# Splits finished in PSUM, finer loads, and the linear-attention context built as (keys × tokens) × value weights

## What was changed

The value projection `v1` of the second attention goes. `kctx` multiplies the transposed tokens of a batch by the exponentials (128 x 512, two token tiles summed), ScalarE copies it out, and `ctx` multiplies it by the value weights, with a contraction over 128 features instead of 256 tokens. The context is loaded a second time, tokens on the partitions, into the old place of `v1`.

The residuals of the three-way splits stay in the PSUM bank instead of going to the SBUF tiles `kr` and `qr`. The first layer norm's application `xn0` goes from VectorE to ScalarE, as scale and shift; clearing the rest of `qst` goes from GpSimd to ScalarE, and ScalarE issues two of the `qst` DMAs. The loads of the second attention's weights, the experts and the last feed-forward are split in pieces with finer waits. All five step lists are new.

```diff
 PE_ORDER = """
...
+kproj.0@0 kproj.1@1 k1.0@2 tp.0.0@3 qproj.0@4 k1.4@5 ktp.0@6 k1.6@7 k1.2@0 tp.0.1@3 k1.1@2 k1.3@1 kproj.2@6 S.0@4
+S.1@3 qproj.1@2 ktp.1@4 k1.5@3 tp.0.2@4 vproj.1@6 ktp.2@0 qproj.2@4 ktp.3@1 S.2@2 S.3@0 vproj.0@6 ktp.4@5 S.4@2 S.5@0
...
+ntp.1.1@1 proj.1@7 etp.3.0@2 etp.3.1@1 ntp.2.1@4 ob.3.0@5 ob.3.1@2 oa.3.1@3 oa.3.0@6 ntp.2.0@1 proj.2@4 tp.3.0@0
+ntp.3.1@1 ntp.3.0@2 ffn.0@3 proj.3@5 tp.3.1@6 ffn.1@0 tp.3.2@1 ffn.2@7 tp.3.3@2 ffn.3@3
 """
 DVE_ORDER = """
...
-hid.3.5 cm.3.1 x3.0 z.1.1 qvar.2 x2.3 on.1.0 z.2.1 on.1.1 qvar.3 z.2.0 x4.0 z.3.1 z.3.0 x3.1 on.2.1 on.2.0 on.3.1
-on.3.0 x3.2 x4.1 x3.3 x4.2 x4.3
...
+on.0.1 z.2.1 z.2.0 x2.3 on.0.0 on.1.1 on.1.0 qvar.3 z.3.1 z.3.0 on.2.1 on.2.0 x3.0 on.3.1 on.3.0 x3.1 x3.2 x4.0 x3.3
+x4.1 x4.2 x4.3
 """
 ACT_ORDER = """
...
+ldx.0 ldcols.0 ldid.0 warm ldx.1 kh.0 ldx.2 kh.1 ldrows.0 xn0.0 xT.0.0 kexp.0 qh.0 tg kEn.0 xn0.1 qst.0.1 qst.0.2 msr
...
@@ loads
-            "ldl1": [("l1", l1_in[:, :, :], A["l1"])],
...
+            "ldl1": [("w1q", l1_in[:, 0, :], A["l1"][:, 0]), ("w1o", l1_in[:, 3, :], A["l1"][:, 3]),
+                     ("lng", l1_in[:, 1, :], A["l1"][:, 1]), ("lnqb", l1_in[:, 2, :], A["l1"][:, 2])],
...
+            "ldct": [(f"ct{h}", ctx_tok[:, half_tiles(h), :], A["ctx"][:, half_tiles(h)]) for h in range(2)],
@@ ScalarE
+            def msr():
+                act.wait_ge(*done_at("msz"))
+                rest = qst[:, :, :].bitcast(F32)[:, :, S // 2:N // 2]
+                end(nc.scalar.copy(rest, zero_col[:, :].unsqueeze(2).to_broadcast([P, SLOTS, (N - S) // 2])), "msr")
...
+            def xn0(n):
+                act.wait_ge(*done_at("pw", 0, n))
+                loaded(act, f"x{n}")
+                for t in range(chunk_tiles(n).start, chunk_tiles(n).stop):
+                    last = nc.scalar.activation(xn[:, t, :], x[:, t, :], ACT.Identity, bias=shift[:, t:t + 1], scale=rstd[:, t:t + 1])
+                end(last, "xn0")
...
-            def v1e(u):
-                evac(v1[:, u, :], bank_of("v1", u)[:, :], "v1", u)
+            def kc(b):
+                if b >= 2:
+                    act.wait_ge(*filled_at("ctx", b - 2))
+                evac(kctx[:, b % 2, :], bank_of("kctx", b)[:, :], "kctx", b)
@@ VectorE (qs in the same way)
-                drain(nc.vector.scalar_tensor_tensor(kr[:, cols], bank_of("kproj", n)[:, 0:cols.stop - cols.start], bk_col,
-                                                     kparts[:, 0, cols], ALU.add, ALU.subtract), "kproj", n)
-                dve.wait_ge(*drained_at("kproj", n))
-                end(nc.vector.tensor_copy(kparts[:, 1, cols], kr[:, cols]), "ks1")
+                bank = bank_of("kproj", n)[:, 0:cols.stop - cols.start]
+                link(nc.vector.scalar_tensor_tensor(bank, bank, bk_col, kparts[:, 0, cols], ALU.add, ALU.subtract))
+                end(nc.vector.tensor_copy(kparts[:, 1, cols], bank), "ks1")
                 dve.wait_ge(*done_at("ks1", n))
-                end(nc.vector.tensor_tensor(kparts[:, 2, cols], kr[:, cols], kparts[:, 1, cols], ALU.subtract), "ks2")
+                drain(nc.vector.tensor_tensor(kparts[:, 2, cols], bank, kparts[:, 1, cols], ALU.subtract), "kproj", n)
@@ TensorE
-            def v1_(u):
-                loaded(pe, "w1v", f"ctx{chunk_of(u // C)}")
-                bank = take_bank(pe, "v1", u)
-                fill(mm(bank[:, :], ctxT[:, u * P:(u + 1) * P], w1kv[:, I1:2 * I1], start=True, stop=True), "v1", u)
-
...
+            def kctx_(b):
+                loaded(pe, f"ct{b // 2}")
                 for c in range(PR):
                     pe.wait_ge(*drained_at("ktp", 2 * c + b // 2))
+                bank = take_bank(pe, "kctx", b)
                 for k in range(C):
-                    pe.wait_ge(*drained_at("v1", b * C + k))
+                    t = b * C + k
+                    last = mm(bank[:, :], ctx_tok[:, t, :], kEn[:, t, :], start=(k == 0), stop=(k == C - 1))
+                fill(last, "kctx", b)
+
+            def ctx_(b):
+                loaded(pe, "w1v")
+                pe.wait_ge(*drained_at("kctx", b))
                 bank = take_bank(pe, "ctx", b)
                 for c in range(PR):
-                    for k in range(C):
-                        t = b * C + k
-                        for par in range(2):
-                            of_head = slice(c * P + D1 * par, c * P + D1 * (par + 1))
-                            last = mm(bank[D1 * par:D1 * (par + 1), c * D1:(c + 1) * D1], kEn[:, t, of_head],
-                                      v1[:, t, of_head], start=(k == 0), stop=(k == C - 1))
+                    for par in range(2):
+                        of_head = slice(c * P + D1 * par, c * P + D1 * (par + 1))
+                        last = mm(bank[D1 * par:D1 * (par + 1), c * D1:(c + 1) * D1], kctx[:, b % 2, of_head],
+                                  w1kv[:, I1 + of_head.start:I1 + of_head.stop], start=True, stop=True)
                 fill(last, "ctx", b)
```

More of the change, by code:

```diff
@@ L64 @@
[L64 to L68, removed]
@@ new lines @@
+ctx.0@0 kctx.2@3 kctx.3@5 mtp.1@7 kctx.1@0 T.0@6 T.1@2 ctx.1@3 T.2@1 T.3@7 S.16@4 S.17@0 ctx.2@6 ctx.3@2 T.4@3 T.5@5
+S.18@1 S.19@4 S.20@7 S.21@0 V.0@2 T.6@3 T.7@5 S.22@6 S.23@1 T.8@2 T.9@4 S.24@3 S.25@7 V.1@5 S.26@0 S.27@2 mtp.2@6
+S.28@4 S.29@1 T.10@5 T.11@3 T.12@6 T.13@7 T.14@0 T.15@2 V.2@5 S.30@4 S.31@3 S.32@6 S.33@1 T.16@7 T.17@0 S.34@2 S.35@5
+V.3@4 S.36@3 S.37@7 mtp.3@6 fa12@0 otp.0.1@1 wqt@4 S.38@2 S.39@6 S.40@5 S.41@0 T.18@3 T.19@7 S.42@4 S.43@2 gram0@6
+mtp.4@3 T.20@5 T.21@7 S.44@0 S.45@6 S.46@4 S.47@3 V.4@2 S.48@5 S.49@0 T.22@7 T.23@6 S.50@4 S.51@3 mtp.5@5 otp.0.0@7
@@ new lines @@
+T.24@6 T.25@0 T.26@5 T.27@4 T.28@2 T.29@3 T.30@6 T.31@1 atp.0@7 V.5@0 V.6@5 T.32@4 T.33@7 T.34@2 T.35@3 aproj.0@6
+T.36@1 T.37@0 T.38@5 T.39@4 S.52@7 S.53@2 V.7@3 V.8@6 otp.1.0@7 S.54@2 S.55@3 otp.1.1@1 tp.1.0@0 T.40@5 T.41@2 mtp.6@4
+logit.0@3 gu.0.0@0 gu.0.1@6 atp.1@5 T.42@1 T.43@7 T.44@4 T.45@3 T.46@2 T.47@5 V.9@1 V.10@7 T.48@0 T.49@1 S.56@4 S.57@3
+T.50@6 T.51@2 T.52@5 T.53@4 T.54@0 T.55@1 S.58@3 S.59@6 V.11@2 V.12@7 S.60@3 S.61@6 S.62@5 S.63@4 aproj.1@0 gu.0.2@1
+otp.2.0@3 gu.0.3@2 gu.0.4@6 gu.0.5@0 wtp.0@1 V.13@5 comb.0.1@2 mtp.7@4 tp.1.1@1 comb.0.0@6 w3@0 otp.2.1@4 logit.1@2
@@ new lines @@
+down.0@1 atp.2@6 T.56@0 T.57@7 T.58@5 T.59@2 aproj.2@3 T.60@4 T.61@6 V.14@0 T.62@7 T.63@5 gu.1.0@1 wtp.1@2 gu.1.1@4
+gu.1.2@6 gu.1.3@0 tp.1.2@7 gu.1.4@3 comb.1.0@5 gu.1.5@2 gu.2.0@1 logit.2@4 comb.1.1@6 V.15@7 down.1@0 otp.3.1@5
+otp.3.0@3 tp.2.0@2 gu.2.1@4 gram.0@6 gu.2.2@7 gu.2.3@2 wtp.2@3 atp.3@5 q.0.1@1 comb.2.1@4 comb.2.0@3 aproj.3@7 q.0.0@5
+gu.2.4@2 gu.2.5@0 wmean@7 tp.2.1@3 tp.1.3@2 down.2@6 logit.3@0 gu.3.0@4 gu.3.1@3 gu.3.2@2 gu.3.3@5 q.1.1@7 q.1.0@1
+gram.1@0 tp.2.2@6 gu.3.4@6 gu.3.5@4 q.2.1@0 etp.0.1@3 wtp.3@2 q.2.0@5 oa.0.1@3 comb.3.0@2 comb.3.1@7 ob.0.1@6
@@ new lines @@
+mx.3 vb.0 mx.4 mx.5 mx.6 mx.7 kmax.7 kz mx.8 mx.9 mx.10 kfin mx.11 mx.12 ctxt.0 mx.13 mx.14 mx.15 qs.2 ctxt.1 mx.16
+mx.17 ctxt.3 ctxt.2 mx.18 mx.19 mx.20 mx.21 mx.22 mx.23 mx.24 mx.25 mx.26 mx.27 mx.28 mx.29 wqm mx.30 mx.31 mx.32
+mx.33 mx.34 mx.35 mx.36 mx.37 mx.38 mx.39 mx.40 mx.41 mx.42 mx.43 mx.44 mx.45 mx.46 mx.47 mx.48 mx.49 mx.50 mx.51
+norm.0 x1.0 mx.52 mx.53 mx.54 mx.55 norm.1 rg.0 hid.0.0 re.0 hid.0.1 mx.56 mx.57 mx.58 mx.59 mx.60 mx.61 x1.1 hid.0.2
+mx.62 hid.0.3 mx.63 hid.0.4 hid.0.5 cm.0.1 cm.0.0 norm.2 rg.1 x2.0 re.1 x1.2 hid.1.0 hid.1.1 hid.1.2 hid.1.3 cm.1.0
@@ L93 @@
+hid.1.4 hid.1.5 cm.1.1 rg.2 re.2 norm.3 hid.2.0 hid.2.1 hid.2.2 hid.2.3 x2.1 x1.3 cm.2.0 hid.2.4 qvar.0 hid.2.5 cm.2.1
+z.0.0 bw z.0.1 x2.2 rg.3 re.3 hid.3.0 qvar.1 hid.3.1 hid.3.2 hid.3.3 z.1.1 hid.3.4 hid.3.5 cm.3.1 cm.3.0 z.1.0 qvar.2
+on.0.1 z.2.1 z.2.0 x2.3 on.0.0 on.1.1 on.1.0 qvar.3 z.3.1 z.3.0 on.2.1 on.2.0 x3.0 on.3.1 on.3.0 x3.1 x3.2 x4.0 x3.3
+x4.1 x4.2 x4.3
 """
 ACT_ORDER = """
-ldx.0 ldcols.0 ldid.0 warm ldx.1 kh.0 ldx.2 ldrows.0 kh.1 xT.0.0 qh.0 tg kexp.0 kEn.0 xT.0.1 qh.1 kh.2 v1e.7 v1e.1
@@ L106 @@
[L106 to L108 removed]
+ldx.0 ldcols.0 ldid.0 warm ldx.1 kh.0 ldx.2 kh.1 ldrows.0 xn0.0 xT.0.0 kexp.0 qh.0 tg kEn.0 xn0.1 qst.0.1 qst.0.2 msr
+xT.0.1 kexp.1 kh.2 xn0.2 kEn.1 qh.1 kexp.2 xT.0.2 kexp.3 kEn.2 kexp.4 kexp.5 qh.2 kEn.4 kexp.6 kEn.5 kEn.3 kEn.6
+mrow.0 kexp.7 ek0 kc.0 kEn.7 kc.2 mrow.1 kc.1 exp.0 exp.1 kc.3 exp.2 exp.3 exp.4 exp.5 ev.0 exp.6 exp.7 exp.8 exp.9
@@ new lines @@
+ev.1 mrow.2 exp.10 exp.11 exp.12 exp.13 exp.14 exp.15 ev.2 exp.16 exp.17 ev.3 mrow.3 fa12e wqte exp.18 exp.19 grame
+mrow.4 exp.20 exp.21 exp.22 exp.23 mrow.5 ev.4 exp.24 exp.25 exp.26 exp.27 attnT.0 exp.28 exp.29 exp.30 exp.31 ev.5
+ev.6 exp.32 exp.33 exp.34 exp.35 ev.7 apa.1.0 exp.36 exp.37 exp.38 exp.39 xT.1.0 ev.8 exp.40 mrow.6 elog.0 exp.41
+th.0.0 th.0.1 attnT.1 exp.42 exp.43 ev.9 exp.44 exp.45 exp.46 exp.47 exp.48 exp.49 exp.50 exp.51 ev.10 exp.52 exp.53
+exp.54 exp.55 ev.11 th.0.2 th.0.3 th.0.4 apa.1.1 th.0.5 combT.0 mrow.7 xT.1.1 w3e ev.12 ev.13 elog.1 attnT.2 exp.56
@@ new lines @@
```

(113 more changed lines are left out.)

61 lines of the change are left out of this document (13 added, 48 removed).

## The computation

```python
x = x + tanh(g_xattn[0]) * L0_xattn(layernorm(x), ctx, adj, mask)   # 16 heads of 8, masked softmax
x = x + tanh(g_ffn[0])   * L0_ffn(layernorm(x))                     # 16 experts of 32, top 4, and a shared one
x = x + tanh(g_xattn[1]) * L1_xattn(layernorm(x), ctx)              # linear attention, 8 heads of 64
x = x + tanh(g_ffn[1])   * L1_ffn(layernorm(x))                     # three 128x128 products and tanh

# L1_xattn
k, v = split(ctx @ Wkv)
q = softmax(layer_norm(x @ Wq, ln_q_g, ln_q_b), axis=-1) * 8        # per head
k = softmax([null_k; k], axis=tokens)
out = q @ (k.T @ [null_v; v])                                       # k.T @ v is 64x64 per batch and head
out = layer_norm(out, ln_out_g, ln_out_b) @ Wout
```

## The kernel as it stood

| | |
|---|---|
| time, median of 3 runs | 212.36 us (210.36 to 212.58) |
| profiled execution | 213.7 us, span 211.9 us |
| TensorE matmul busy | 179.8 us, 85% of the span |
| VectorE busy | 169.7 us, 80% |
| ScalarE busy | 105.0 us, 50% |
| GpSimd busy | 90.8 us, 43% |
| chain that ended last, by engine | DVE 35%, PE 33%, issue 16%, POOL 9%, DMA 3% |

### One profiled run, no edit

The page is one execution under the profiler, slowest core; times in us unless marked ns, Lnnn a source line. Parts: engine busy times, 40 slices in busy tenths (PEclk is TensorE's granted clock), DMA queues, the critical chain, the costliest instruction groups (busy, mean ns, idle before and its releaser), DMA issues.

```text
span 211.9 us, 5096 instructions
## 1 busy us (share of the span) xinstructions
PE 179.8 (85%) x1592; PEld 115.3 (54%) x1592; DVE 169.7 (80%) x670; ACT 105.0 (50%) x257; POOL 90.8 (43%) x141
## 2 busy tenths in 40 slices
PE   2193978999895798899999999999999997989843
PEld 0151424557342653375444766746779866678721
DVE  3979996999827699979985399888797899999730
ACT  3041247674673048574478384286362523747241
POOL 4749999605975881001002211362034307573330
PEclk9998599999999999999999999999999999999975
DMA  5816865954892000000000000000000000000001
GB/s 132 278 45 171 255 183 133 146 120 113 223 346 77 1 1 5 1 29 0 3 4 3 0 3 0 2 3 0 0 5 0 2 3 0 0 26 3 2 25 50
DMA packets 11806, 12.67 MB, mean 60 GB/s; under 512 B 1844, under 2 KB 9348, under 8 KB 11652
## 3 DMA queue, kind: packets, MB, share of 16 engines
q1 hardware_dynamic: 10916, 11.59, 20.8%
q10 hardware_dynamic: 864, 0.76, 1.2%
HBM read 7.33 MB, written 0.52 MB: 37 GB/s over the span
## 4 chain that ended last, share of the span: by engine, by line
DVE 35%; PE 33%; issue 16%; POOL 9%; DMA 3%; ACT 2%; SPq 1%; DVEq 0%; POOLq 0%; ACTq 0%
DVE unread L986 8%; PE bank L1187 5%; PE bank L1320 4%; DMA ctxT<-in_ctxT 3%; PE bank L1343 3%; DVE kEn L1084 3%; PE bank L1216 3%; PE bank L1405 3%; DVE on L1148 3%; DVE ostat L1153 2%; PE bank L1290 2%; PE bank L1378 2%; DVE v L1130 2%; POOL ctx_bd L628 2%; PE bank L1379 2%
## 5 line engine op out<-in xcount | busy, mean ns | idle before, releaser
L986 DVE CUSTOM_DVE_ANT_0 unread<-bank,adjm 128x256 bf16<-128x256 f32 x128 | 45.2, 418 | 4.6 <-PE bank L1285 4.6
L777 ACT ACTIVATE et<-bank 128x512 f32<-128x512 f32 x64 | 33.6, 597 | 9.6 <-PE bank L1290 9.4
L1320 PE MATMUL bank<-adds,identb 128*32 128x512 bf16 x256 | 19.7, 384 | 2.2 <-DVE mx L986 1.4
L515 POOL TENSOR_SCALAR vare<-mv 128x2 f32<-128x2 f32 (+1 forms) x15 | 3.6, 243 | 34.1 <-DVE mv L872 34.0
L1343 PE MATMUL bank<-et,vaug 128*32 128x256 f32 x256 | 16.1, 383 | 0.0
L729 ACT ACTIVATE xn<-x,shift,rstd 128x128 f32<-128x128 f32 x24 | 10.5, 485 | 8.7 <-POOL shift L520 8.7
L1378 PE MATMUL bank<-xnT,w_gate 128*128 128x256 f32 x48 | 14.7, 388 | 0.0
L1379 PE MATMUL bank<-xnT,w_up 128*128 128x256 f32 x48 | 14.3, 379 | 0.0
L817 ACT ACTIVATE kEn<-bank 128x256 f32<-128x256 f32 x24 | 9.0, 381 | 9.7 <-PE bank L1379 8.0
L653 POOL CAST wparts<-wts 128x32 bf16<-128x32 f32 x4 | 0.8, 209 | 29.2 <-DVE wts L1062 29.2
L1187 PE MATMUL bank<-ident,xn 128*128 128x128 f32 x32 | 7.0, 311 | 6.7 <-issue 3.6
(11 more groups left out here) (192 smaller groups left out, 449.4 us busy)
## 6 DMA issues: line engine op xcount, KB each, us to landing
mask<-in_mask SPq DMA_DIRECT2D x4, 256.0 KB, 6.1
maskT<-in_maskT SPq DMA_DIRECT2D x4, 256.0 KB, 5.7
l_in<-in_l SPq DMA_DIRECT2D x1, 1024.0 KB, 9.4
kst<-kparts SPq DMA_DIRECT2D x12, 64.0 KB, 2.6
qst<-qparts SPq DMA_DIRECT2D x12, 64.0 KB, 2.1
kst<-kparts SPq DMA_DIRECT2D x6, 128.0 KB, 3.0
adds<-adjparts SPq DMA_DIRECT2D x6, 128.0 KB, 3.6
qst<-qparts SPq DMA_DIRECT2D x6, 128.0 KB, 2.5
```

The lines of the kernel that those rows point to most:

```text
L777: drain(nc.scalar.activation(et[:, j % (2 * SH), :, :].rearrange("p c s -> p (c s)"), bank_of("T", j)[:, :], ACT.Exp), "T", j)
L986: last = nc.vector.tensor_tensor_reduce(out=unread[:, i % 2, qc, :], in0=bank[:, qc * S:(qc + 1) * S], in1=adjm[:, b % 2, qc, :], scale=1. ...
L1320: mm(bank_of("T", k)[32 * r:32 * r + 32, :], identb[:, P:P + 32], adds[:, b % 2, r, :], start=True, stop=False)
```

## Timing with the edit

The kernel now needs 4.0% less time.

| | before | after |
|---|---|---|
| time, median | 212.47 us (210.36 to 213.59) | 203.37 us (203.2 to 208.5) |
| ratio after / before | | 0.9602, 95% interval 0.9556 to 0.9648 |

The gain is 9.1 us where 4.9 were forecast.

What follows compares the result with a forecast made beforehand. VectorE was taken to lead the first 60 us, with TensorE waiting and close to full behind 80 us. Terms 2.3 + 2.1 + 1.0 + 1.0 - 1.5 = 4.9 us, from 212.4 to about 207.5 us, range 202.5 to 213.

Steps and rivals of the forecast that it cites:

- VectorE leads the first 60 us, and what it is spared counts: First 60 us: VectorE loses 6.5 us of work, of which 2.1 us on the chain and about 1 us of casts count.
- Two casts of 1.46 us lose 0.97 us each with the residual in the bank: First residual casts on VectorE: 1.46 us each against 0.49 us for a bank pass, 1.9 us less for both.
- The context's halved matmuls are worth 2.3 us, the projection's replacement nothing: TensorE: context at half its matmuls saves 2.3 us; value projection, 8.9 us, replaced by equal shape and count, saves nothing.
- Finer loads and a later place of the setup give back 1 us between 60 and 80 us: TensorE's 4.0 us idle between 60 and 80 us, with setup waiting for whole loads: perhaps 1 us won back.
- The tail loses 1.5 us, since more normalization steps stand behind the last attention output: Tail: three of the four last normalization steps come behind the last attention output, priced at 1.5 us lost.
- The other side, ScalarE holding up the first queries: Start: ScalarE's 5 us more normalization plus clearing delays first queries and key exponentials; with the tail, 215 us; slower 0.16.

## Review

### Why the prediction was right in direction and short by half

**The main cause.** The new order of the steps brings the transposed scores of the first attention, on which the exponentials and everything behind hang, about 6 us forward, and makes the stretch behind them some 3 us shorter. They began at 51.3 us before and at 45.4 us in a variant that has the changed kernel's steps and lists up to 119 us and the old order behind (5.9 us); from there to the end of the span it was 160.6 us before and 157.3 us in the changed kernel's profile (3.3 us). Together 9.2 us, put together from three traced executions, where 9.1 us were measured. The changed kernel's own profile, of an execution of 208.5 us, has them from 49.4 us only; that its executions of 203.4 us begin them near 45.4 us is inferred from the variant.

The table has all eleven kernels that were traced, one execution each: when the first scores (for the row maxima) begin, when the transposed ones do, how long it is from the one to the other, and how long from there to the end. "Pause filled" has four extra matmuls in a pause of TensorE at 16 us; "load order" is whether the second token chunk and the key weights are loaded ahead of the first mask and the adjacency (new) or behind them (old); "VectorE's old work" is the first normalization on VectorE and the residuals in SBUF; "old start" and "old tail" have the old order ahead of, or behind, the transposed scores.

| kernel | first scores, us | transposed, us | between, us | span, us | rest, us |
|---|---|---|---|---|---|
| before | 20.6 | 51.3 | 30.7 | 211.9 | 160.6 |
| before, pause filled | 21.5 | 51.3 | 29.8 | 210.6 | 159.3 |
| before, new load order | 20.4 | 50.9 | 30.5 | 208.3 | 157.4 |
| new steps, old lists | 21.0 | 57.0 | 36.0 | 214.0 | 157.0 |
| changed, old start | 25.8 | 64.0 | 38.2 | 222.7 | 158.7 |
| old steps, new lists | 34.1 | 57.7 | 23.6 | 218.5 | 160.8 |
| changed, old load order | 27.8 | 50.5 | 22.7 | 206.5 | 156.0 |
| changed, old context | 25.2 | 49.8 | 24.6 | 209.1 | 159.3 |
| changed, VectorE's old work | 26.3 | 50.0 | 23.7 | 205.9 | 155.9 |
| changed, old tail | 21.6 | 45.4 | 23.8 | 205.0 | 159.6 |
| changed | 26.5 | 49.4 | 22.9 | 206.7 | 157.3 |

From the first scores to the transposed ones it takes 29.8 to 38.2 us where the start has the old order and 22.7 to 24.6 us where it has the new one, the old steps in the new order (23.6) among them. With the new order TensorE is busy 21.5 and VectorE 23.0 us in that stretch (changed kernel with the old tail), with the old one 28.2 and 27.9 us (kernel before). With the old order of the tail put back alone the time is 3.6 us longer (207.0 instead of 203.4 us), about the 3.3 us above; but the three kernels with the old lists throughout and the old steps differ by 3.2 us in the rest, so this part is known less well.

**No part makes the gain by itself.** The new order needs first scores that begin early, and this is what the cheaper steps and the order of the first loads give it: with the order of the loads taken back alone they begin at 27.8 us, with VectorE's old work at 26.3, with all old steps at 34.1, in the undisturbed changed start at 21.6. The new steps in the old lists took 217.0 us, 4.6 us more than before; the old steps in the new lists took 218.6 us. Of these, only both together give 203.4 us. Taken back alone from the changed kernel, the order of the first loads costs 4.4 us, the old context 6.1, VectorE's old work 6.0, the old order of the tail 3.6: 20 us in sum, more than twice the gain, since the first three all delay the same step, the first scores, in their traces. The old context's share of that delay is not its own: the changed kernel's profile has it too (26.5 us), where a tiny operation of VectorE waits for a memset of GpSimd.

Point by point:

- *VectorE leads the first 60 us, and what it is spared counts.* Right that it counts, wrong in how. With only its normalization and its residual copies put back, the kernel took 209.3 us, 6.0 us more, where the sum counted 3.1 of 6.5 us. But the loss is not VectorE's work one for one: a normalization that took 2.77 us, through a memset of GpSimd, holds up the queries' split in three parts, their DMAs and so the first scores (26.3 instead of 21.6 us), and the stretch behind them is as long as without it (23.7 and 23.8 us).
- *Two casts of 1.46 us lose 0.97 us each with the residual in the bank.* About 1 us each did go, but the 1.46 us was the mean of 2.62 us beside a memset and 0.29 us undisturbed. The cast out of the bank takes 0.42 us, so the term was a wait for GpSimd and not a cheaper pass.
- *The context's halved matmuls are worth 2.3 us, the projection's replacement nothing.* The matmuls did go from 4.6 to 2.5 us, and with the old context put back alone the trace has 2.0 to 3.4 us more behind the transposed scores than the other kernels with the new tail, which agrees, though kernels with the same lists differ there by as much. But in the old order the replacement costs time, because it waits for the exponentials while the old projection needed only loads: from the first scores to the transposed ones it was 36.0 instead of 30.7 us. Counting TensorE's time alone missed this.
- *Finer loads and a later place of the setup give back 1 us between 60 and 80 us.* TensorE's idle time there fell by 1.2 us (4.03 to 2.84). That the finer loads did it was not tried alone.
- *The order of the steps in the first 50 us* was not priced, though it is the largest part: 23.8 instead of 30.7 us from the first scores to the transposed ones.
- *The order of the loads* was not in the sum at all, though the diff puts the second token chunk and the key weights ahead of the mask: 4.4 us when taken back. The trace before had shown TensorE waiting for exactly that chunk, 4.7 us, up to 9.66 us.
- *The tail loses 1.5 us, since more normalization steps stand behind the last attention output.* Wrong in sign, and off by 5.1 us: the old order of the tail made the changed kernel 3.6 us slower (207.0 us). In the old order TensorE waited 2.8 us for normalized tiles, in the new one 0.7 us.
- *The other side, ScalarE holding up the first queries*, did not come: ScalarE was 6.68 us busy of 20 to 30 us, and giving its work back to VectorE, together with the residual copies, costs 6 us.
- TensorE's clock is not the cause in the kernel before: with the pause filled, the granted clock stayed at 1.00 (2.4 GHz) between 20 and 30 us instead of 0.68, the transposed scores began at 51.3 us all the same, and the time was 213.3 us. Nor did it delay the first scores in the changed kernel's profile, where it was 0.68 in the same stretch: TensorE stood idle for 3.05 us just ahead of them, so its pace was not what held them up.

That the time came out within the stated range is partly luck: the sum had the tail with the wrong sign and nothing for the two orders that mattered most.

What stays open: how the 4.4, 6.1 and 6.0 us would share out if VectorE's and GpSimd's operations never met, what part the finer loads have, which moves in the new order shorten the stretch, and what the clock is worth behind the first scores of the changed kernel.

### What to carry to other kernels

In a kernel of fixed step lists, look for the first step that the long middle hangs on, and read what releases it: here it began between 45 and 64 us, and the rest took 156 to 161 us in all eleven kernels. Then split what lies ahead of it once more, here at the first scores: one part went with the order of the steps (23 to 25 us or 30 to 38), the other with the steps and the loads. Cheaper steps and a new order are one change: price a step by when it may run as well as by how long it takes. Do not take the mean of a group for the cost of a step: 1.46 us was 2.62 and 0.29. A cast or a tensor-scalar operation of VectorE on SBUF beside a long memset of GpSimd can take the memset's time; here a cast out of PSUM (0.42 us) and two normalizations on ScalarE (0.88 us) each ran beside a memset undisturbed.
